# Splitting the weights of the last four experts earlier, on another engine, through DRAM

**Trace summary.** How to read it: one execution, slowest core, us unless ns; L and a number is a source line. 1 busy time by engine, 2 the same in 40 slices (tenths; PEclk the granted TensorE clock), 3 DMA queues, 4 the chain that set the end, 5 groups by cost and what they waited for, 6 DMA issues and landing times.

```text
span 923.2 us, 19397 instructions
## 1 busy us (share of the span) xinstructions
PE 799.4 (87%) x6517; PEld 538.8 (58%) x6518; DVE 546.9 (59%) x1002; ACT 387.5 (42%) x888; POOL 192.0 (21%) x182
## 2 busy tenths in 40 slices
PE   0589967999899999999999999473699999999991
PEld 0455554564344544444444446472699999999980
DVE  6889986761841351111511248598577777777760
ACT  1568867541021121110211132660466666666660
POOL 4401210000011001110000011100254444444431
PEclk9999969999999999999999999655799999999996
DMA  9100000000000000000001353841132333222324
GB/s 292 32 1 1 2 1 1 2 1 2 1 0 0 1 0 1 0 0 1 0 1 45 124 193 138 310 152 45 30 46 45 48 49 51 46 45 45 47 38 125
DMA packets 32269, 45.27 MB, mean 49 GB/s; under 512 B 3285, under 2 KB 28165, under 8 KB 32037
## 3 DMA queue, kind: packets, MB, share of 16 engines
q1 hardware_dynamic: 22936, 32.45, 10.3%
q0 software_dynamic: 8768, 12.20, 8.2%
q10 hardware_dynamic: 524, 0.10, 0.1%
HBM read 33.59 MB, written 13.70 MB: 51 GB/s over the span
## 4 chain that ended last, share of the span: by engine, by line
PE 73%; DVE 16%; ACT 5%; issue 2%; DMA 1%; SPq 1%; POOL 0%; POOLq 0%; DVEq 0%; ACTq 0%
PE ps L1435 26%; PE ps L1229 13%; PE ps L1230 13%; PE ps L1231 13%; DVE mem L638 3%; DVE mem L758 2%; PE ps L1485 2%; DVE mem L654 1%; DVE mem L640 1%; PE ps L1266 1%; DVE mem L645 1%; PE ps L1508 1%; PE ps L1479 1%; ACT mem L1054 1%; DVE mem L582 1%
## 5 line engine op out<-in xcount | busy, mean ns | idle before, releaser
L1229 PE MATMUL ps<-mem 128*128 128x128 f16 (+3 forms) x1376 | 328.6, 264 | 10.8 <-DVE mem L756 3.9
L1230 PE MATMUL ps<-mem 128*128 128x128 f16 (+3 forms) x1376 | 330.6, 265 | 0.0
L1231 PE MATMUL ps<-mem 128*128 128x128 f16 (+3 forms) x1376 | 330.2, 264 | 0.0
L1435 PE MATMUL ps<-mem 128*128 (+2 forms) x1200 | 255.4, 374 | 1.1 <-DVE mem L524 1.1
L1435 PEld LDWEIGHTS ps<-mem 128*128 128x128 f16 x1200 | 117.3, 98 | 136.5 <-ACT mem L1054 1.2
L1229 PEld LDWEIGHTS ps<-mem 128*128 128x128 f16 (+1 forms) x1376 | 135.0, 98 | 42.4 <-issue 7.8
L1231 PEld LDWEIGHTS ps<-mem 128*128 128x128 f16 (+1 forms) x1376 | 135.2, 98 | 31.8
L1230 PEld LDWEIGHTS ps<-mem 128*128 128x128 f16 (+1 forms) x1376 | 135.0, 98 | 28.8
L1203 ACT ACTIVATE mem<-ps,mem 128x128 f32<-128x128 f32 x352 | 101.1, 382 | 86.2 <-PE ps L1231 86.2
L771 DVE TENSOR_TENSOR mem<-ps,mem 128x512 f32 (+2 forms) x30 | 19.0, 674 | 188.0 <-PE ps L1435 187.2
L472 POOL TENSOR_TENSOR mem<-mem 128x512 f32<-128x512 f32 (+1 forms) x30 | 38.0, 1286 | 392.2 <-ACT mem L1143 285.1
(11 more groups left out here) (267 smaller groups left out, 807.3 us busy)
## 6 DMA issues: line engine op xcount, KB each, us to landing
mem<-L_ffn_W SPq DMA_DIRECT2D x16, 1024.0 KB, 7.5
ysum<-mem SPq DMA_DIRECT2D x5, 512.0 KB, 9.1
xrows<-mem SPq DMA_DIRECT2D x5, 512.0 KB, 7.2
out<-ysum SPq DMA_DIRECT2D x4, 625.0 KB, 7.0
mem<-x SPq DMA_DIRECT2D x2, 768.0 KB, 5.7
mem<-L_gnn_W SPq DMA_DIRECT2D x3, 512.0 KB
mem<-L_gnn_Wf SPq DMA_DIRECT2D x4, 256.0 KB
mem<-L_ffn_b SPq DMA_DIRECT2D x1, 1024.0 KB, 4.5
```

The lines of the kernel that those rows point to most:

```text
L1229: pe.matmul(out_, w_hi, x_hi, start=first, stop=False)
L1230: pe.matmul(out_, w_hi, x_lo, start=False, stop=False)
L1231: return pe.matmul(out_, w_lo, x_hi, start=False, stop=last)
L1435: ins = pe.matmul(ps[:, bass.ds(2 * (c % 2) + f, 1), 0:n], g_[:, s_, f * P:(f + 1) * P], at[:, bass.ds(c * NT + s_, 1), 0:n], start=s_ == ...
```

**Timings so far.**

| what | value |
|---|---|
| time, median of 3 | 924.16 us (923.45 to 926.72) |
| profiled execution, its own time | 924.95 us |
| its span | 923.2 us, 19397 instructions |
| TensorE busy | 799.4 us (87%) |
| VectorE busy | 546.9 us (59%) |
| ScalarE busy | 387.5 us (42%) |
| GpSimd busy | 192.0 us (21%) |
| chain that ended last | TensorE 73%, VectorE 16%, ScalarE 5% |
| loads of expert weights | 16 of 1024 KB, 7.5 us to landing |
| TensorE busy from 580 to 640 us of the span | 30.96 us, at half clock from 584 us |

**Computes.**

```python
edge_index = jnp.stack([src, dst])          # 2500 nodes, 42500 edges, 256 features
xn = _layernorm(x, axis=-1)
x = x + gnn(xn, edge_index, ...) + mix(xn[None], ...)[0]
x = x + ffn(_layernorm(x, axis=-1)[None], ...)[0]
...
# gnn: three edge-convolution layers (mean over the incoming edges, relu), then a projection
# ffn: 8 experts, the top 2 of each node
logits = xt @ Wr + br
h = gelu(einsum('end,edh->enh', xe, W1) + b1)   # W1: 8 x 256 x 1024
y = einsum('enh,ehd->end', h, W2) + b2          # W2: 8 x 1024 x 256
```

**Patch.** Halves 0 to 7 are now split by ScalarE and VectorE in layer three (halves 6 and 7 are added behind chunk four). Halves 8 to 15, the last four experts, are split by GpSimd in 32 pieces of 128 x 512 while layers one and two run: 8 pieces in layer one, 24 in layer two, behind its own work for each chunk. A piece is loaded, multiplied by 64 into the high part, multiplied by 64 in place, subtracted into the low part, and both parts are stored to `wsplit` in DRAM. Later each expert's 2 MB are loaded from there into their home, when that is free: expert 4 after the splits of layer three, expert 5 after its last sums, experts 6 and 7 after the barrier and the projection. The ten splits in the routing go away. GpSimd's loop over the layers is unrolled.

```diff
--- before.py
+++ after.py
@@ -93,6 +93,7 @@
         xrows = nc.dram_tensor("xrows", (NP, D), F32).ap()
 
         ysum = nc.dram_tensor("ysum", (NP + P, D), F32).ap()
+        wsplit = nc.dram_tensor("wsplit", (NE // 2 * P, 4 * 2048), F16).ap().rearrange("(e p) n -> e p n", p=P)
 
 
         off = 0
@@ -287,13 +288,25 @@
         NPAIR = NB_MAIN // 2
         BIAS_DMAS = 6
         Y_DVE = 8
-        SPLIT_AFTER = ((), (), (0, 1), (2, 3, 4, 5))
+        SPLIT_AFTER = ((), (), (0, 1), (2, 3, 4, 5, 6, 7))
         IN_LAYER = sum(len(p) for p in SPLIT_AFTER)
-        BESIDE = 2 * NE - IN_LAYER - 9
-        EARLY = 9
         X_PARTS = ((0, 6), (6, 13), (13, NT - 1))
         DEG_BANK = (4, 2, 3, 6, 7)
         X_BANK = (4, 5, 6, 7, 2, 3, 0, 1, 2, 3)
+
+        PIECE = 512
+        NPIECE = 4 * (2 * NE - IN_LAYER)
+        NFIRST = 8
+        PIECES_IN = {(0, 1): range(0, 3), (0, 2): range(3, 6), (0, 3): range(6, NFIRST)}
+        PIECES_IN.update({(1, c): range(NFIRST + 5 * c, min(NFIRST + 5 * c + 5, NPIECE)) for c in range(NC)})
+
+        def piece(p):
+            if p < NFIRST:
+                raw, hi, lo = 6144, 12288, 13312
+            else:
+                raw, hi, lo = ((6144, 0, 3072), (12288, 8192, 9216))[p % 2]
+            return view(WR_B + raw, [PIECE], F32), view(WR_B + hi, [PIECE], F16), view(WR_B + lo, [PIECE], F16)
+        assert IN_LAYER == NE and NPIECE == 32
 
         NKV = NT // 2
         HOT_FOLD = 2 * NKV + 2
@@ -369,15 +382,54 @@
             sp.dma_start(wr, I["L0_ffn_Wr"].rearrange("(k p) e -> p k e", p=P)).then_inc(S("wr_in"), 16)
             sp.dma_start(br, I["L0_ffn_br"].partition_broadcast(P)).then_inc(S("wr_in"), 16)
 
-            for i in range(2 * NE):
+            def piece_in(p):
+                i, q = IN_LAYER + p // 4, p % 4
                 e, w = divmod(i, 2)
-                if i < RAW_IN_AT:
-                    sp.wait_ge(S("agg"), 2 * NC + -(-(8192 * i + 12288 + 8192) // (AT_B // NC)))
-                if i == RAW_IN_AT:
-                    sp.wait_ge(S("f3"), NT)
+                raw = piece(p)[0]
+                if p:
+                    sp.wait_ge(S("pieces"), p if p <= NFIRST else p - 1)
+                if p == NFIRST + 1:
+                    sp.wait_ge(S(f"piece_out{(NFIRST - 1) % 2}"), 32 * ((NFIRST - 1) // 2 + 1))
+                rows = (I["L0_ffn_W1"], I["L0_ffn_W2"])[w][e].rearrange("(k p) n -> p k n", p=P)
+                if w == 0:
+                    o = (q % 2) * PIECE
+                    sp.dma_start(raw, rows[:, q // 2, o:o + PIECE]).then_inc(S(f"piece_in{p % 2}"), 16)
+                else:
+                    sp.dma_start(raw.rearrange("p (k n) -> p k n", n=D), rows[:, 2 * q:2 * q + 2, :]).then_inc(S(f"piece_in{p % 2}"), 16)
+
+            def piece_out(p):
+                i, q = IN_LAYER + p // 4, p % 4
+                e, w = divmod(i, 2)
+                sp.wait_ge(S("pieces"), p + 1)
+                for h, part in enumerate(piece(p)[1:]):
+                    o = 4096 * w + 2048 * h + PIECE * q
+                    sp.dma_start(wsplit[e - NE // 2, :, o:o + PIECE], part).then_inc(S(f"piece_out{p % 2}"), 16)
+
+            sp.wait_ge(S("agg"), 1)
+            for p in range(NPIECE + 1):
+                if p > NFIRST and p < NPIECE:
+                    piece_in(p)
+                if p:
+                    piece_out(p - 1)
+                if p <= NFIRST:
+                    piece_in(p)
+
+            for i in range(IN_LAYER):
+                e, w = divmod(i, 2)
+                sp.wait_ge(S("agg"), 2 * NC + -(-(8192 * i + 12288 + 8192) // (AT_B // NC)))
                 src = (I["L0_ffn_W1"], I["L0_ffn_W2"])[w][e].rearrange("(k p) n -> p k n", p=P)
                 sp.dma_start(ew_raw[i].rearrange("p (k n) -> p k n", k=(KD, KH)[w]), src).then_inc(S(f"ew_in{e}"), 16)
-            barrier(sp)
+            for u in range(2):
+                sp.wait_ge(S(f"piece_out{u}"), 32 * (NPIECE // 2))
+            for e in range(NE // 2, NE):
+                if e == NE // 2:
+                    sp.wait_ge(S("ew_lo"), IN_LAYER)
+                if e == NE // 2 + 1:
+                    sp.wait_ge(S("agg"), 3 * NC)
+                if e == NE // 2 + 2:
+                    barrier(sp)
+                    sp.wait_ge(S("f3"), NT)
+                sp.dma_start(mem[:, e * EWN:(e + 1) * EWN], wsplit[e - NE // 2]).then_inc(S("w_late"), 16)
 
             for q in range(NC):
                 sp.dma_start(ysum[q * 512:(q + 1) * 512, :].rearrange("(t p) d -> p t d", p=P), acc[:, 4 * q:4 * q + 4, :]).then_inc(S("sum_init"), 16)
@@ -389,7 +441,6 @@
                     sp.wait_ge(S("y"), 4 * (q + 1) - Y_DVE)
                 sp.dma_start(xrows[q * 512:(q + 1) * 512, :].rearrange("(t p) d -> p t d", p=P), xn2[:, 4 * q:4 * q + 4, :]).then_inc(S("xrows"), 16)
 
-            sp.wait_ge(S("ew_lo"), 2 * NE)
             sp.dma_start(b2_all, I["L0_ffn_b2"].rearrange("e d -> (e d)").partition_broadcast(P)).then_inc(S("b2_in"), 16)
             barrier(sp)
 
@@ -464,12 +515,24 @@
             pool.nop()
 
             pool.wait_ge(S("rcnt"), NC)
-            with pool.Fori(0, 3) as l:
+            for l in range(3):
                 for c in range(NC):
                     for f in range(2):
                         n = 512 if c < NC - 1 else LASTC
                         pool.wait_ge(S("own"), 2 * NC * l + 2 * c + f + 1)
                         pool.tensor_tensor(tmp_p[:, f, 0:n], tmp_p[:, f, 0:n], has[:, c * 512:c * 512 + n], ALU.mult).then_inc(S("own_has"), 1)
+                    for p in PIECES_IN.get((l, c), ()):
+                        raw, hi, lo = piece(p)
+                        pool.wait_ge(S(f"piece_in{p % 2}"), 16 * (p // 2 + 1))
+                        if 0 < p < NFIRST:
+                            pool.wait_ge(S(f"piece_out{(p - 1) % 2}"), 32 * ((p - 1) // 2 + 1))
+                        if p >= NFIRST + 2:
+                            pool.wait_ge(S(f"piece_out{p % 2}"), 32 * (p // 2))
+                        pool.tensor_scalar(hi, raw, WS, None, ALU.mult).then_inc(S("piece_hi"), 1)
+                        pool.wait_ge(S("piece_hi"), 2 * p + 1)
+                        pool.tensor_scalar(raw, raw, WS, None, ALU.mult).then_inc(S("piece_hi"), 1)
+                        pool.wait_ge(S("piece_hi"), 2 * p + 2)
+                        pool.tensor_tensor(lo, raw, hi, ALU.subtract).then_inc(S("pieces"), 1)
             barrier(pool)
             pool.iota(blk, [[1, NB]], base=0, channel_multiplier=0, allow_small_or_imprecise_dtypes=True)
             pool.iota(iota_pos, [[1, P], [0, 2]], base=0, channel_multiplier=0, allow_small_or_imprecise_dtypes=True)
@@ -815,8 +878,6 @@
             v.scalar_tensor_tensor(nmr, mv[:, :, 0], -1.0, rs, ALU.mult, ALU.mult).then_inc(S("nmr"), 1)
             for t in range(Y_DVE):
                 v.tensor_scalar(xn2[:, t, :], acc[:, t, :], mv[:, t, 0:1], rs[:, t:t + 1], ALU.subtract, ALU.mult).then_inc(S("y_first"), 1)
-            for i in range(IN_LAYER, IN_LAYER + EARLY):
-                low_weights(i)
             v.wait_ge(S("logits"), NT // 2)
             v.wait_ge(S("wr_in"), 32)
             step(v.tensor_tensor(logit, ps[:, 2, 0:NT * NE].rearrange("p (t e) -> p t e", e=NE),
@@ -887,8 +948,6 @@
                 v.tensor_scalar(hot_n[:, :, 3], hot_b, node_lo[:, 0:1], None, ALU.mult)
                 v.tensor_tensor(hot_n[:, :, 0:3], hot_b.rearrange("p k (g n) j -> p k g n j", g=1).to_broadcast([P, TQ // 2, 3, NB, 2]),
                                 node_w[:, c].rearrange("p k g (o j) -> p k g o j", o=1).to_broadcast([P, TQ // 2, 3, NB, 2]), ALU.mult).then_inc(S("place"), 1)
-                if c < BESIDE:
-                    low_weights(IN_LAYER + EARLY + c)
 
             step(v.tensor_tensor(blk_ge, blk.rearrange("p (b o) -> p b o", o=1).to_broadcast([P, NB, NE]),
                                  cs.rearrange("p (o e) -> p o e", o=1).to_broadcast([P, NB, NE]), ALU.is_ge))
@@ -906,8 +965,7 @@
             step(v.tensor_tensor(unused, unused, y_free, ALU.mult))
             v.scalar_tensor_tensor(y_row, found, -1.0, unused, ALU.add, ALU.add).then_inc(S("rows_known"), 1)
             v.wait_ge(S("blk_e"), 1)
-            for i in range(IN_LAYER + EARLY + BESIDE, 2 * NE):
-                low_weights(i)
+            v.wait_ge(S("w_late"), 16 * (NE // 2))
             v.sem_inc(S("e_xe"), 2)
             v.sem_inc(S("e_lo"), 2)
             v.sem_inc(S("e_yt"), 2)
@@ -1169,8 +1227,6 @@
 
 
             for h in range(NT // 2):
-                if h:
-                    high_weights(IN_LAYER + h - 1)
                 a.wait_ge(S("yT"), h + 1)
                 if h >= 2:
                     a.wait_ge(S("logits"), h - 1)
@@ -1178,8 +1234,6 @@
 
             a.wait_ge(S("diff"), 1)
             a.activation(wgt[:, 1], wgt[:, 1], ACT.Exp).then_inc(S("wexp"), 1)
-            for i in range(IN_LAYER + EARLY, 2 * NE):
-                high_weights(i)
             a.sem_inc(S("e_gelu"), 2)
```

**Estimate beforehand.** TensorE was taken to bound the layers, VectorE the tail of layer three, a serial chain the routing. Minus 2.2 us in the routing and plus 0.7 us in the tail gave minus 1.5 us: 923 us, between 917 and 931 us.

**Effect.** Change in run time: +1.4%.

The kernel became slower: 937.52 us (median of 4 executions, 934.85 to 940.41) against 923.81 us (4 executions: the three of the table above and one more), a ratio of 1.0142 (95% interval 1.0115 to 1.0169). The profiled execution has a span of 938.6 us, 15.4 us more than the profiled one of before.

The account below looks back on a forecast made before the run.

Parts of the forecast that it names:

- the fit of GpSimd's work into its gaps: Layer two: twenty pieces at 4.5 us just fit before the last chunk, in four chunks of some 20 us plus 15.43 us.
- The price of a piece: GpSimd, layers one and two: three operations on 512 columns each, estimated at 3 to 6 us with load and store waits.
- The rival: Layer two: at 5.5 us a piece GpSimd gates the last chunk, TensorE waits about 12 us, 935 us; slower 0.25.
- nine: Routing: removing these VectorE passes, 595.23 to 616.69, uncovers TensorE's transposes and logit products ending 616.67; gains next to nothing.
- The tenth: Routing: a VectorE pass at 632.71 standing in the chain by itself; removing it gains 2.2 us.
- Six splits instead of four: Layer three, after chunk four: at 2.37 us each they end near 565.9, so VectorE starts the last chunk 1.7 us late.
- The barrier after the projection: After layer three: no loads queued before it; the square root starts when ScalarE's 1.28 us table load ends, at 585.4.
- this tail: Behind layer three: VectorE ends near 584.0 instead of 582.3, the square root starts at 585.4 instead of 584.67; plus 0.7 us.

**Why the prediction was wrong.**

The forecast was 923 us, no change of note. Measured were 937.5 us, slower by 1.4%.

**The main cause** is that GpSimd, given the 32 pieces of weights behind its own work, reached its product for the last chunk of layers one and two too late. VectorE needs that product to finish the layer, TensorE needs VectorE to empty its banks: TensorE stood still for 5.7 and 4.0 us, restarted at half clock, and lost 8.1 and 6.6 us. With the same 32 pieces placed so that this product is ready before VectorE asks for it, the kernel took 923.49 us, 14.0 us less than the change. With the kernel before merely delayed on GpSimd by idle operations, no pieces and no traffic, it took 938.82 us, against 923.42 us undelayed in the same session.

**The step that failed** is the fit of GpSimd's work into its gaps, by which the prediction put the layers at no cost: "Twenty pieces stand ahead of the last chunk of layer two; at 4.5 us they just fit", that is 90 us in some 95 us. The price of a piece was not the error: in layer two it was 4.38 us, three operations of 1.49, 1.49 and 1.15 us, 4.27 us from one piece to the next where nothing was in the way and up to 4.76 us beside VectorE's sums. The sum was. It left out GpSimd's own products, four of 2.24 us ahead of the last. From the first product of layer two (357.86) to the last (454.50) went 96.6 us: 20 times 4.38 and 4 times 2.24. VectorE was ready for the last at 452.4 and can go on with the first of its two halves, which takes 1.0 us, so 93.5 us were there: GpSimd was 3.1 us late, and VectorE waited 3.2 us. Without the forgotten 9 us it would have been 6 us early; without the 2.3 us that the twenty pieces lost beside VectorE it would still have been late.

**A term that was missing**: the prediction did not price layer one at all. Its eight pieces share one buffer, so each load begins only when the piece before is done, and they come every 8.1 us rather than 4.4. Three of them take 24 us, and a chunk takes TensorE 19.9 us. GpSimd began the last product of that layer at 325.95, where VectorE was ready for it at 321.46; that is the larger of the two stalls. A second buffer for layer one was not tried.

**A price that was missing**: a stall costs more than its wait. The granted clock was 1.00 before the 4.0 us in which TensorE stood still and 0.50 behind them, and the next twelve matmuls cost 2.5 us more than at 1.00. In the five stalls that the runs show, the cost was 1.5 to 2.6 us above the wait.

**The rival had the right mechanism and the wrong condition.** The prediction named the way to the other side: at 5.5 us a piece GpSimd gates the last chunk of layer two, TensorE waits about 12 us, 935 us. A piece took 4.38 us, the wait in layer two was 4.0 us and not 12, and the larger stall was in layer one, of which the rival says nothing. That its 935 us lie near the measured 937.5 is luck: two waits of 9.7 us together and some 5 us of half clock came to about what it had as one wait.

**What held, and a smaller miss.** Of the ten VectorE passes that leave the routing, nine stood beside the logit products, and the forecast gave nothing for them: TensorE takes 23.2 us for these products with or without the other engines' work. The tenth, alone on the chain, gave its 2.2 us as forecast. Six splits instead of four behind chunk four of layer three made VectorE 1.6 us late (1.7 forecast). The barrier after the projection, with no loads queued ahead of it, gave back 1.0 us as forecast, but the projection itself ran 1.2 us longer than before, 0.8 us of it because GpSimd's product was late here too (it ended at 584.3, and VectorE's sum took 1.93 us instead of 1.16); so this tail cost 1.8 us in all and not 0.7. With the pieces in time, the 2.2 us of gain were there and VectorE was 1.6 us late as in the change, and the medians show no difference (923.49 against 923.42 us). With layer three split 4 and 4 as well, the tail goes, and the kernel took 920.88 us, ratio 0.9977 (0.9959 to 0.9995).

**What to carry to other kernels.**

An engine with low utilisation is free only up to its next deadline: add up everything that stands ahead of that deadline in its program order, its own work included, and put as much of the extra work behind the deadline as does not fit before it. GpSimd was busy for 35% of the span and still made two stalls. Moving four of the 32 pieces behind the last product of their layer, and spreading the others more evenly, was worth 14 us. And before work is moved off two engines, see what runs beside it: nine of the ten passes hid behind TensorE, so their removal could not pay.

**What the runs showed that was not expected.**

On GpSimd a multiplication by a constant, one operand of 128 x 512 float32, took 1.49 us (median of 102 in the kernel that was only delayed, minimum 1.488), longer than the product of two tensors of that size, 1.13 us.

VectorE's sum of two SBUF tensors (two of 128 x 512) took 1.28 us while GpSimd was idle and 2.25 us in layer two beside the pieces, while its mean with one operand in PSUM stayed at 1.29 us. The Trainium skill, SBUF — State Buffer, "SBUF: two separate sides", says that GpSimd and a VectorE operation with two SBUF inputs exclude each other for the length of an instruction; the two numbers agree with that. Inside a layer that cost no time, since VectorE has slack there. At the end of layer two it did: the two operations for which TensorE waited took VectorE 1.65 us longer than before. GpSimd lost time as well: beside VectorE's sums one of its multiplications took up to 1.93 us instead of 1.49.

The 16.8 MB of extra traffic cost nothing that could be measured: with the pieces in time, layer two ran from its first chunk to its last in 76.74 us, as before (76.75).
